# Stages merged, wide mixing matmuls, and inverse transforms that read x from its own tile

## The chip, the cores and the metric

The kernel runs on all 8 cores of one Trainium2 chip; each core has two of the sixteen images. The time is that of the slowest core, in device microseconds (us). Five engines work side by side: PE (matmul; PEld is its weight load), DVE (VectorE), ACT (ScalarE), POOL (GpSimd) and SP (SyncE, which issues transfers).

## The reference

An image is 256 x 256 pixels with 32 channels. Four layers follow each other, each x = x + f(norm(x)), the norm over 16 groups of two channels:

- layer 0: a cubic spline per channel (eight bases, weights W);
- layer 1: relu(spectral + x W + b). Spectral: a cosine transform along w and a Fourier transform along h, the lowest 32 x 32 modes, each mixed by its own complex 32 x 32 matrix R, and back;
- layer 2: a scan over rows, each relu(conv of 5 taps along w of (row + the row before it, as computed) + b);
- layer 3: gelu(spectral + x W + b) with a two-dimensional Fourier transform and 16 x 16 modes.

```python
u = mode_mix(R, low_modes(transform(x)))      # layers 1 and 3
x = x + act(inverse(u) + x @ W + b)           # relu, gelu
```

All is float32, apart from a part of the scan.

## The kernel before

Both images lie in SBUF for the whole program, in a tile X of 128 partitions by 16384 floats: partition = (four neighbouring pixels along w) x 32 channels, column = (image, h, j), with j = w / 4 from 0 to 63. A second tile of the same size, ARENA, is work space, and PS is the accumulator (PSUM) with eight banks of 512 floats a partition. The program is a list of stages. Each is an `nc.Block` in which every engine has its own list of instructions, tied by semaphores; at the end of a block all engines wait for each other. The order is load_images, first_norm, spline_layer, forward(1), mix(1), inverse(1), norm(2), scan, forward(3), mix(3), inverse(3).

**load_images** (L302). SP lands 32 tiles of image 0 (L291), PE transposes each (L298), ACT copies it to X (L346), DVE takes its statistics (L362). At the end SP and POOL issue the first pair of the spline's input tiles, `spline_fetch` (L557: transfers from X to ARENA, eight on each queue for a pair), after 31 of the 32 copies. **first_norm** (L481): DVE's chain (L445 to L466), two small matmuls (L474), a root on ACT (L479); meanwhile SP and POOL issue the second pair, and SP lands the first tiles of image 1. **spline_layer** (L561): for each of 32 pieces three clamps (DVE, L614), three squares (ACT, L685, into four buffers SQ) and 3 x 2 x 4 matmuls (PE, L710: four column strips of 32, 512 columns each).

**forward** (L745). Transforms and the norm's statistics; at its end 32 transposes (L878) turn the spectrum into eight banks, which ACT (five, L929) and DVE (three, L813) copy to SBUF, and 256 small matmuls (L895) give the modes. In layer 3 norm matmuls (L513) stand between the transposes at c = 12, 20 and 24, and ACT waits for `norm_chain_3` before its first copy.

**mix** (L935). The weights of 16 x 8 modes are one piece, 1 MB, fetched (L397) into five places; layer 1 has eight pieces, layer 3 two. For each mode and quarter `a` there is one matmul (L1036) with 32 columns of weights and 8 moving columns; a matmul in float32 has two records in the trace. DVE prepares the moving operand (L995), ACT and DVE take the results (L955, L956), DVE transposes them (L1003).

**inverse** (L1059). First `deal` spreads the mixed modes, then PE computes the waves (L1230: 32 rows of weights, 64 moving columns), the spectral part transformed along w, which `wave_out` (L1133 on DVE, a copy through L1268 on ACT) puts into MIXER. The image is then done in 64 chunks of two columns j, 16 chunks to a segment; the next segment's waves are computed in batches between the chunks. For a chunk PE has four matmuls (L1255) over all 128 rows: 64 rows hold W of the product with x, 64 rows the waves, whose moving operand is the table gh. Both operands are made ready beforehand: `spread_weights` (L1140) repeats W beside the waves in MIXER, POOL fills gh into four MOVING tiles (L1193), and `stage` (L1155 on POOL and DVE, L1268 on ACT) copies x of the chunk into MOVING. `columns(n)` of X are pairs of floats, one pair every 64 floats. In layer 1 DVE finishes the chunk (L1313, add bias, max) and takes the next norm's statistics (L1318). In layer 3 ACT does gelu (L1291), DVE adds it to x (L1310), and four chunks later PE transposes the result (L1215, full array), ACT copies it (L1268) and SP sends it out.

The order inside an engine is written out by hand, by the loops shown here; no planner is involved.

Of the kernel before, what the change touches and what calls it, by code (L numbers as in the profile page):

```python
# [12 lines left out]
P = 128  # L13
# [3 lines left out]
def build_program(nc, x, grid, spline_w, r_pack, w1t, b1, w2, b2, k_pack, w3, b3,  # L17
# [4 lines left out]
    ACT = mybir.ActivationFunctionType  # L22
# [6 lines left out]
    CH = 512  # L29
# [10 lines left out]
    with ctx:  # L40
# [240 lines left out]

        def x_tile(n):
            return X[:, n * CH:(n + 1) * CH]
# [18 lines left out]
        def load_images():  # L302

            turned, copied = S("turned"), S("tile_in_place")
            BANKS = 8

            with nc.Block() as block:
                @block.gpsimd
                def _(eng):
                    for t in (wc, vms):  # L310
                        eng.memset(t[:, :], 0.0).then_inc(c_cleared, 1)
                    for dst, src in const_loads:
                        eng.dma_start(dst, src).then_inc(c_loaded, 16)

                    eng.wait_ge(c_cleared, 2)
                    for dst, src in block_loads:
                        eng.dma_start(dst, src).then_inc(c_loaded, 16)
                    spline_places(eng)
                    eng.wait_ge(S("places_made"), 1)
                    eng.wait_ge(c_loaded, 16 * (len(const_loads) + len(block_loads)))  # L320
                    eng.wait_ge(copied, TILES - 1)
                    spline_fetch(eng, range(1), 1)

                @block.sync
                def _(eng):
                    for dst, src in knot_loads:
                        eng.dma_start(dst, src).then_inc(S("knots_loaded"), 16)
                    eng.dma_start(ident[:, :], c_ident).then_inc(S("ident_loaded"), 16)
                    for n in range(TILES):
                        land(eng, n)  # L330
                    eng.wait_ge(copied, TILES - 1)
                    spline_fetch(eng, range(1), 0)

                @block.tensor
                def _(eng):
                    eng.wait_ge(S("ident_loaded"), 16)
                    for n in range(TILES):
                        if n >= BANKS:
                            eng.wait_ge(copied, n - BANKS + 1)
                        turn_tile(eng, n, n % BANKS).then_inc(turned, 1)  # L340

                @block.scalar
                def _(eng):
                    for n in range(TILES):
                        eng.wait_ge(turned, n + 1)
                        eng.activation(x_tile(n), PS[:, n % BANKS, :], ACT.Copy).then_inc(copied, 1)  # L346

                @block.vector
                def _(eng):
                    tiles, links = iter(range(TILES)), iter(range(1000))  # L350

                    def every_second():

                        if next(links) % 2:
                            measure()

                    def measure():

                        n = next(tiles, None)
                        if n is not None:  # L360
                            eng.wait_ge(copied, n + 1)
                            eng.bn_stats(stats[:, n * 6:n * 6 + 6], x_tile(n))  # L362

                    for _ in range(FIRST_MEASURED):
                        measure()
                    spline_constants(eng, every_second)
                    for _ in range(TILES):
                        measure()
# [1307 lines left out]
```

## Time and profile before

| | us |
|---|---|
| median of three runs | 1165.06 (1164.66 to 1168.83) |
| profiled execution: time, span | 1162.31, 1160.5 |
| PE busy | 1025.6 (88%) |
| DVE busy | 891.8 (77%) |
| ACT busy | 820.3 (71%) |
| POOL busy | 569.0 (49%) |

The page gives one execution on its slowest core, 7. Busy shares are means over stages with different limits. The two lines below cut the span in 40 slices of 29 us: PE's busy tenths, and the clock granted to PE in tenths of full speed.

```profile
PE   5369999999999999954688899999999998579998
...
PEclk9779999999999999985798999999999998689999
```

Stages, by the first and last instruction in the timeline: load and norm to 63 us, spline to 449, forward 1 to 517.5, mix 1 517.8 to 553.5, inverse 1 553.7 to 662, norm 2 and scan to 979.4, forward 3 981 to 999, mix 3 to 1010.9, inverse 3 from 1011 to the end.

### The profile page before, as it was taken

The page shows a single profiled execution, that of the slowest core. Times are in us where ns is not written, and L with a number is a line of the kernel's source. Part 1 is how long each engine was busy: PE and PEld are TensorE (multiplying, and loading weights), DVE is VectorE, ACT ScalarE, POOL GpSimd, SP SyncE. Part 2 cuts the span into 40 slices and gives each one's busy share as a digit, 9 for nine tenths or more (in the row PEclk, how much of TensorE's full clock was granted, in tenths as well). Part 3 has the DMA queues.
Part 4 walks back from the last instruction along what each step waited for, and adds up shares of the span by engine and source line. Part 5 has one row for each costly group of instructions (what it writes and reads, how often), then busy time and mean ns, then how long its engine had stood idle before and what let it go on. Part 6 is the DMA issues. An engine that isn't in the chain of part 4 may idle for free. (4 is left out here: it accounts for less than half of the span.)

```text
span 1160.5 us, 24241 instructions; the slowest of 8 cores (1155.6 to 1160.5 us)
## 1 busy us (share of the span) xinstructions
PE 1025.6 (88%) x9858; PEld 519.3 (45%) x9858; DVE 891.8 (77%) x1567; ACT 820.3 (71%) x927; POOL 569.0 (49%) x676
## 2 busy tenths in 40 slices
PE   5369999999999999954688899999999998579998
PEld 4223233322222224744455555555555554456665
DVE  5669999998999998963879835555555556797787
ACT  3379999999999996631899544455544552388898
POOL 6224555655576640000878424444444444298674
PEclk9779999999999999985798999999999998689999
DMA  7778888777787862024000020000000000013334
GB/s 235 190 186 222 210 220 222 187 176 196 167 203 176 196 148 73 1 92 132 7 1 1 1 86 1 1 1 1 2 1 2 1 1 1 3 56 117 120 120 173
DMA packets 51870, 113.94 MB, mean 98 GB/s; under 512 B 13952, under 2 KB 14464, under 8 KB 51504
## 3 DMA queue, kind: packets, MB, share of 16 engines
q1 hardware_dynamic: 38640, 78.24, 24.0%
q0 software_dynamic: 13120, 34.16, 12.5%
q8 instruction: 78, 1.28, 0.4%
q14 instruction: 32, 0.26, 0.1%
HBM read 28.47 MB, written 16.78 MB: 39 GB/s over the span
## 5 line engine op out<-in xcount | busy, mean ns | idle before, releaser
L685 ACT ACTIVATE arena<-arena,spline_knots 128x2048 f32<-128x2048 f32 x192 | 367.1, 1998 | 14.9 <-DVE arena L614 14.9
L710 PE MATMUL ps<-arena,w_taps 128*32 128x512 f32 x3072 | 357.9, 600 | 18.2 <-ACT arena L685 16.0
L557 POOL DMA_DIRECT2D arena<-images x256 | 213.0, 840 | 192.5 <-DVE arena L614 165.6
L614 DVE TENSOR_SCALAR arena<-arena,spline_knots 128x2048 f32<-128x2048 f32 x192 | 256.5, 1342 | 25.7 <-PE ps L710 11.3
L1524 POOL TENSOR_TENSOR images<-images,arena 64x256 f32<-64x256 f32 (+1 forms) x192 | 133.5, 695 | 190.2 <-ACT arena L1497 180.1
L710 PEld LDWEIGHTS ps<-arena,w_taps 128*32 128x32 f32 x3072 | 88.8, 109 | 266.2 <-issue 174.6
L1465 DVE SCALAR_TENSOR_TENSOR arena<-ps,small,arena 128x128 f32<-128x128 f32 (+1 forms) x256 | 90.1, 352 | 128.2 <-PE ps L1585 127.6
L1585 PE MATMUL ps<-arena,w_taps 128*128 128x130 f32 (+1 forms) x1024 | 182.4, 301 | 2.5 <-DVE arena L1465 0.4
L1585 PEld LDWEIGHTS ps<-arena,w_taps 128*128 128x128 f32 x1024 | 133.4, 190 | 99.6 <-DVE arena L1465 99.6
L1155 POOL COPY arena<-images 64x512 f32<-64x512 f32 x128 | 156.6, 1256 | 38.2 <-PE ps L1255 37.2
L1497 ACT ACTIVATE arena<-ps,small 128x520 f32<-128x520 f32 x64 | 44.6, 697 | 152.9 <-DVE arena L1465 149.4
L1255 PE MATMUL ps<-arena 128*64 128x256 f32 x1024 | 138.6, 411 | 6.8 <-ACT arena L1268 5.4
L1572 PE MATMUL ps<-pad_cols,pad_rows 64*128 64x390 bf16 x456 | 112.7, 326 | 0.0
L1483 ACT ACTIVATE arena<-images,row_shift,row_scale 128x256 f32<-128x256 f32 x189 | 106.3, 595 | 5.0 <-PEq L522 4.1
L1268 ACT ACTIVATE arena<-images 64x512 f32<-64x512 f32 x96 | 99.1, 1084 | 1.3 <-PE ps L1255 1.0
L1268 ACT ACTIVATE arena<-ps 64x512 f32<-64x512 f32 (+1 forms) x108 | 89.3, 838 | 8.1 <-PE ps L1230 4.7
L1255 PEld LDWEIGHTS ps<-arena 128*64 128x64 f32 x1024 | 72.3, 145 | 46.5 <-issue 9.9
L1310 DVE TENSOR_TENSOR images<-images,arena 128x512 f32<-128x512 f32 x64 | 75.7, 1204 | 20.1 <-ACT arena L1291 20.1
L1313 DVE SCALAR_TENSOR_TENSOR images<-ps,small,images 128x512 f32<-128x512 f32 x64 | 50.8, 794 | 15.5 <-PE ps L1255 15.4
L1230 PE MATMUL ps<-w_inverse,spectrum_stage 32*64 32x64 f32 x1024 | 33.9, 300 | 29.3 <-ACT arena L1268 9.4
L298 PE MATMUL ps<-ident,images 128*128 128x128 f32 x256 | 45.2, 319 | 14.3 <-DMA images<-in_x 14.0
L1448 DVE STREAM_TRANSPOSE arena<-images 128x256 f32<-128x256 f32 x128 | 55.5, 434 | 0.3 <-POOL images L1524 0.3
(196 smaller groups left out, 1096.8 us busy)
## 6 DMA issues: line engine op xcount, KB each, us to landing
arena<-images SPq DMA_DIRECT2D x256, 128.0 KB, 4.5
arena<-images POOLq DMA_DIRECT2D x256, 128.0 KB, 4.6
images<-in_x SPq DMA_DIRECT2D x64, 256.0 KB, 6.2
out<-arena SPq DMA_DIRECT2D x64, 256.0 KB, 2.0
arena<-in_r_pack SPq DMA_DIRECT2D x8, 1024.0 KB, 6.8
arena<-in_k_pack SPq DMA_DIRECT2D x2, 1024.0 KB, 8.6
w_taps<-in_w SPq DMA_DIRECT2D x40, 4.0 KB, 1.7
w_forward<-in_c_dw POOLq DMA_DIRECT2D x1, 128.0 KB, 3.2
```

What stands on the lines that cost most here:

```text
L557: eng.dma_start(PAIR[k % 2][lane * C:(lane + 1) * C, q * 2 * SC:(q + 1) * 2 * SC], X[q * C:(q + 1) * C, k * 2 * SC:(k + 1) * 2 * SC])\
L614: eng.tensor_scalar(SQ[n % 4].rearrange("p (q n) -> p q n", q=Q), u, ktab[:, at + d:at + d + 1], ktab[:, at + 3 + d:at + 4 + d], ALU.max, ...
L685: eng.activation(SQ[n % 4], SQ[n % 4], ACT.Square, bias=ktab[:, at + 6 + d:at + 7 + d]).then_inc(squared, 1)
L710: last = eng.matmul(PS[q * C:(q + 1) * C, i % 3 * 2 + part, :], diag[:, at:at + C], SQ[n % 4][:, q * SC:(q + 1) * SC], start=(d == 0), sto ...
L1155: copy(MOVING[n % len(MOVING)][k][OF_X[k]], columns(n)[OF_X[k]].rearrange("p h j -> p j h")).then_inc(staged_at(k, n)[0], 1)
L1255: last = eng.matmul(bank(n)[OF_X[k], :, jj], MIXER[k][:, n % CPI * 2 + jj, :], MOVING[n % len(MOVING)][k][:, jj, :], start=True, stop=True)
L1268: return eng.activation(dst, src, ACT.Copy)
L1465: eng.scalar_tensor_tensor(v, product((h - 1) % H), bias_neg2[:, :], z, ALU.max, ALU.add)\
L1483: ins = eng.activation(dst, src, ACT.Identity, bias=row_shift[half, e:e + 1], scale=row_scale[half, e:e + 1])
L1524: return eng.tensor_tensor(x, x, r[half, parity, :, :, shift:shift + J], ALU.add)
L1572: eng.matmul(PS[:, 5, 0:6 * JS].rearrange("p (r b j) -> p r b j", r=3, b=B), pad_rows[:, :], pad_cols[:, :].rearrange("p (b j) -> p b j", ...
L1585: last = eng.matmul(product(h), w, v, start=(shift == 1 and d == 0), stop=(d == 1))
```

## The change

load_images, first_norm and spline_layer become one block. The first spline pair is fetched after 26 copies; matmuls that nobody reads (`keep_busy`) stand around the norm's matmuls on PE. In forward ACT copies six banks of eight in layer 1 and all in layer 3. Mixing has two matmuls per mode with 64 columns of weights and 16 moving columns (each quarter's product with the other quarter's columns is computed too and not read); the host packs the weights so that a piece is one run of 8 KB a partition; fillers stand between pieces. In the inverse, MOVING, `stage`, `spread_weights` and POOL's fills go. x enters by matmuls of its own, `add_x`, from `columns(n)` of X, in two quarters of the array (64 rows, 64 columns each), one chunk ahead; `add_waves` adds the waves' part in the other two quarters to the same bank, once `x_mixed` says that x of this chunk is in.

```diff
+        def keep_busy(eng, bank, times, cols=CH):
+            for _ in range(times):
+                eng.matmul(PS[:, bank, 0:cols], ident[:, :], X[:, 0:cols], start=True, stop=True)
...
-            eng.dma_start(PIECE[n % len(PIECE)].rearrange("p (a k i) -> p a k i", a=4, i=C), src)\
+            src = pack[i][:, part * KP * 4 * C:(part + 1) * KP * 4 * C]
+            eng.dma_start(PIECE[n % len(PIECE)], src).then_inc(piece_loaded(layer, n)[0], 16)
...
-        def spline_layer():
+        def load_and_spline():
...
                 @block.sync
                 def _(eng):
+                    load_sync(eng)                      # as before, but the first pair after copied 26
+                    spline_fetch(eng, range(1, 2), 0)
+                    for n in range(TILES, TILES + AHEAD // 2):
+                        land(eng, n)
...
                 @block.gpsimd
                 def _(eng):
-                    spline_fetch(eng, range(2, NSC // 2), 1)
+                    load_gpsimd(eng)
+                    eng.wait_ge(copied, TILES)
+                    spline_fetch(eng, range(1, NSC // 2), 1)
...
                 @block.vector
                 def _(eng):
+                    load_vector(eng)
+                    eng.wait_ge(S("first_measured"), 1)
+                    eng.wait_ge(S("places_made"), 1)
+                    eng.wait_ge(c_loaded, ALL_CONSTS)
+                    first_norm_vector(eng, 0, first_sums)
...
                 @block.scalar
                 def _(eng):
+                    load_scalar(eng)
+                    first_norm_scalar(eng, 0)
...
                 @block.tensor
                 def _(eng):
+                    load_tensor(eng)
+                    eng.wait_ge(c_loaded, ALL_CONSTS)
+                    eng.wait_ge(copied, TILES)
+                    keep_busy(eng, 7, 1)
+                    first_norm_tensor(eng, 0, first_sums, 0)
+                    keep_busy(eng, 7, 1)
+                    first_norm_tensor(eng, 0, first_sums, 1)
+                    keep_busy(eng, 7, 6)
...
-            turned_bank = (0, 1, 2, 4, 5, 6, 7, 3)
+            turned_bank = (0, 1, 2, 4, 5, 6, 7, 0)
+            BY_ACT = {1: 6, 3: 8}[layer]
...
-                        if layer == 3 and c in (12, 20, 24):
+                        if layer == 3 and c in (16, 24, 31):
...
-                            eng.wait_ge(S(f"norm_chain_{layer}"), NORM_LINKS[layer])
+                            eng.wait_ge(vt_a, acts_before + 1)
...
+                    keep_busy(eng, 5, 2 if layer == 1 else 1)       # end of forward
...
-                    else:
-                        eng.wait_ge(S("norm_chain_3"), 2)
-                    for b in range(5):
-                        if b == (0 if layer == 1 else 3):
+                    for b in range(BY_ACT):
+                        if b == (0 if layer == 1 else 6):
...
+                    keep_busy(eng, 5, 2 if layer == 1 else 1)       # start of mix
...
-                                for a in range(4):
-                                    last = eng.matmul(PS[a * C:(a + 1) * C, u, k * 8:(k + 1) * 8], w[:, a * KP + kk, :],
-                                                      stage[u][:, :, k * 4 + a], start=True, stop=True)
+                                for b in range(2):
+                                    last = eng.matmul(PS[b * 64:(b + 1) * 64, u, k * 16:(k + 1) * 16],
+                                                      w[:, (2 * kk + b) * 64:(2 * kk + b + 1) * 64],
+                                                      stage[u][:, :, k * 4 + 2 * b:k * 4 + 2 * b + 2],
+                                                      start=True, stop=True)
                             last.then_inc(S("pieces_mixed"), 1)
+                            if n + 1 < nchunk * parts:
+                                keep_busy(eng, 5, 1, 512)
+                    keep_busy(eng, 5, 2)
...
+                    keep_busy(eng, 7, 1)
                     eng.wait_ge(dealt, 4)
                     make_waves(range(WAVES), range(CG))
+                    keep_busy(eng, 7, 3)
+                    def add_x(n):
+                        if n >= NBANK:
+                            eng.wait_ge(psum_read, n - NBANK + 1)
+                        at = n // CPI * P
+                        for k in range(2):
+                            last = eng.matmul(bank(n)[OF_X[k]], wcs[OF_X[k], at + k * HALF:at + (k + 1) * HALF],
+                                              columns(n)[OF_X[k]], start=True, stop=False)
+                        last.then_inc(x_mixed, 1)
+                    def add_waves(n):
+                        s = n // PER_SEGMENT
+                        if n % PER_SEGMENT == 0:
+                            for k in range(2):
+                                eng.wait_ge(waves_out[k], (s + 1) * WAVES)
+                        eng.wait_ge(x_mixed, n + 1)
+                        for jj in range(2):
+                            for k in range(2):
+                                last = eng.matmul(bank(n)[OF_X[k], :, jj], MIXER[k][OF_WAVE[k], n % CPI * 2 + jj, :],
+                                                  gh[OF_WAVE[k], :], start=False, stop=(jj == 1))
+                        last.then_inc(summed, 1)
+                    for k in range(2):
+                        eng.wait_ge(waves_out[k], WAVES)
+                    add_x(0)
                     for n in range(CHUNKS):
                         if next_waves(n):
                             at = n % (2 * EVERY) // 2 * CG // 2
                             make_waves(next_waves(n), range(at, at + CG // 2))
-                        for jj in range(2):
-                            for k in range(2):
-                                last = eng.matmul(bank(n)[OF_X[k], :, jj], MIXER[k][:, n % CPI * 2 + jj, :],
-                                                  MOVING[n % len(MOVING)][k][:, jj, :], start=True, stop=True)
-                        last.then_inc(summed, 1)
+                        if n + 1 < CHUNKS:
+                            add_x(n + 1)
+                        add_waves(n)
                         if UNITS and n >= UNIT_LAG:
                             turn_out(n - UNIT_LAG)
```

## Rows read from the trace of the kernel before

**Rows 1.** Timeline, 36 to 68 us: start, length, engine, line, tiles, count [idle before, releaser]

```profile
39.36 5.44 DVE L362 BATCH_NORM_STATS2 stats<-images 128x6 f32<-128x512 f32 x9
40.00 20.86 SPq L557 DMA_DIRECT2D arena<-images  x16
...
51.70 1.02 DVE L445 BATCH_NORM_AGGREGATE small<-stats 128x2 f32<-128x192 f32 x1 [6.91 <-PEq L307]
...
57.35 0.36 DVE L466 TENSOR_TENSOR w_taps<-channel_eye,stats 128x192 f32<-128x192 f32 x1
...
63.40 5.12 DVE L614 TENSOR_SCALAR arena<-arena,spline_knots 128x2048 f32<-128x2048 f32 x4 [5.69 <-PEq L484]
...
66.84 1.94 PE L710 MATMUL ps<-arena,w_taps 128*32 128x512 f32 x8 [11.98 <-ACT arena L685]
```

**Rows 2.** Waits, 515 to 555 us: who waited for whom: us, times, longest

```profile
PE ps L1036 <- issue: 15.4, 7, 3.5
```

**Rows 3.** Timeline of the mixing of layer 1

```profile
520.27 2.52 PE L1036 MATMUL ps<-spectrum_stage,arena 128*32 128x8 f32 x171 [5.76 <-DVE spectrum_stage L995]
...
530.44 1.89 PE L1036 MATMUL ps<-arena 128*32 128x8 f32 x128 [2.22 <-issue]
...
552.07 1.41 DVE L1003 STREAM_TRANSPOSE arena<-arena 32x256 f32<-32x256 f32 x4
```

**Rows 4.** Groups by shape, 566 to 661.5 us: busy, mean ns, idle before, releasers

```profile
L1313 DVE SCALAR_TENSOR_TENSOR images<-ps,small,images 128x512 f32<-128x512 f32 x64 | 50.8, 794 | 15.5 <-PE ps L1255 15.4
L1318 DVE BATCH_NORM_STATS2 stats<-images 128x6 f32<-128x512 f32 x63 | 43.8, 696 | 0.0
```

**Rows 5.** Timeline: finishes of the inverse of layer 1, thirteen steps apart

```profile
643.56 0.78 DVE L1313 SCALAR_TENSOR_TENSOR images<-ps,small,images 128x512 f32<-128x512 f32 x1
...
660.31 0.76 DVE L1313 SCALAR_TENSOR_TENSOR images<-ps,small,images 128x512 f32<-128x512 f32 x1
```

**Rows 6.** Stretches: length, busy time (count) by engine, then clock, DMA share, GB/s

```profile
core 7: us, PE busy (x) PEld busy (x) DVE busy (x) ACT busy (x) POOL busy (x), PEclk, DMA share, GB/s
...
1036.00:1108.00 72.00, 68.81 (x648) 46.15 (x647) 58.88 (x57) 63.93 (x90) 60.14 (x40) 0.98 0.32 120
...
1021.60:1025.10 3.50, 3.48 (x20) 1.78 (x20) 2.18 (x2) 1.61 (x3) 3.38 (x3) 0.54 0.00 0
517.80:553.70 35.90, 15.23 (x1024) 14.47 (x1024) 16.01 (x64) 4.30 (x20) 0.00 (x0) 0.50 0.46 146
```

**Rows 7.** Timeline of PE in the inverse of layer 3

```profile
1073.05 1.21 PE L1230 MATMUL ps<-w_inverse,spectrum_stage 32*64 32x64 f32 x32 [0.57 <-ACT arena L1268]
1074.19 1.08 PE L1255 MATMUL ps<-arena 128*64 128x256 f32 x8
1075.21 0.85 PE L1215 MATMUL ps<-ident,images 128*128 128x128 f32 x4
...
1090.56 1.21 PE L1230 MATMUL ps<-w_inverse,spectrum_stage 32*64 32x64 f32 x32 [0.79 <-ACT arena L1268]
```

**Rows 8.** Timeline of PE at the start of the spline

```profile
77.64 5.36 PE L710 MATMUL ps<-arena,w_taps 128*32 128x512 f32 x48
```

**Rows 9.** Timeline: start of the inverse of layer 1

```profile
555.95 2.41 PE L1230 MATMUL ps<-w_inverse,spectrum_stage 32*64 32x64 f32 x128 [5.02 <-ACT spectrum_stage L1268]
558.24 3.67 ACT L1268 ACTIVATE arena<-ps 64x512 f32<-64x512 f32 x4 [2.34 <-PE ps L1230]
...
563.91 3.65 PE L1255 MATMUL ps<-arena 128*64 128x256 f32 x16
...
565.94 0.78 DVE L1313 SCALAR_TENSOR_TENSOR images<-ps,small,images 128x512 f32<-128x512 f32 x1 [3.36 <-PE ps L1255]
```

**Rows 10.** Groups by shape in the inverse of layer 3

```profile
L1291 ACT ACTIVATE arena<-ps,small 128x512 f32<-128x512 f32 x32 | 22.1, 690 | 6.9 <-PE ps L1255 6.5
...
L1268 ACT ACTIVATE arena<-ps 128x512 f32<-128x512 f32 x32 | 19.1, 596 | 0.9 <-PE ps L1215 0.4
L1268 ACT ACTIVATE arena<-images 64x512 f32<-64x512 f32 x17 | 18.5, 1087 | 0.1
```

**Rows 11.** Timeline: first spectrum copies of layer 3

```profile
985.01 1.58 ACT L929 ACTIVATE arena<-ps 128x512 f32<-128x512 f32 x3 [4.15 <-DVE small L410]
```

More of the change, by code:

```diff
@@ L300, in turn_tile @@
             return last
[L302 to L368, printed above, removed]
@@ new lines, in build_program, with load_gpsimd @@
+        turned, copied = S("turned"), S("tile_in_place")
+        BANKS = 8
+        ALL_CONSTS = 16 * (len(const_loads) + len(block_loads))
+        def load_gpsimd(eng):
+            for t in (wc, vms):
+                eng.memset(t[:, :], 0.0).then_inc(c_cleared, 1)
+            for dst, src in const_loads:
+                eng.dma_start(dst, src).then_inc(c_loaded, 16)
+            eng.wait_ge(c_cleared, 2)
+            for dst, src in block_loads:
+                eng.dma_start(dst, src).then_inc(c_loaded, 16)
+            spline_places(eng)
+            eng.wait_ge(S("places_made"), 1)
+            eng.wait_ge(c_loaded, 16 * (len(const_loads) + len(block_loads)))
+            eng.wait_ge(copied, 26)
+            spline_fetch(eng, range(1), 1)
@@ new lines, in load_sync, with load_tensor @@
+        def load_sync(eng):
+            for dst, src in knot_loads:
+                eng.dma_start(dst, src).then_inc(S("knots_loaded"), 16)
+            eng.dma_start(ident[:, :], c_ident).then_inc(S("ident_loaded"), 16)
+            for n in range(TILES):
+                land(eng, n)
+            eng.wait_ge(copied, 26)
+            spline_fetch(eng, range(1), 0)
+        def load_tensor(eng):
+            eng.wait_ge(S("ident_loaded"), 16)
+            for n in range(TILES):
+                if n >= BANKS:
+                    eng.wait_ge(copied, n - BANKS + 1)
+                turn_tile(eng, n, n % BANKS).then_inc(turned, 1)
@@ new lines, in load_scalar, with load_vector, every_second, measure @@
+        def load_scalar(eng):
+            for n in range(TILES):
+                eng.wait_ge(turned, n + 1)
+                eng.activation(x_tile(n), PS[:, n % BANKS, :], ACT.Copy).then_inc(copied, 1)
+        def load_vector(eng):
+            tiles, links = iter(range(TILES)), iter(range(1000))
+            def every_second():
+                if next(links) % 2:
+                    measure()
+            def measure():
+                n = next(tiles, None)
+                if n is not None:
+                    eng.wait_ge(copied, n + 1)
+                    last = eng.bn_stats(stats[:, n * 6:n * 6 + 6], x_tile(n))
+                    if n == TILES - 1:
+                        last.then_inc(S("first_measured"), 1)
+            for _ in range(FIRST_MEASURED):
+                measure()
+            spline_constants(eng, every_second)
+            for _ in range(TILES):
+                measure()
@@ L569, in spline_layer @@
             sums = [PS[:, 6 + n, 0:1] for n in range(2)]
+            first_sums = [PS[:, 4 + n, 0:1] for n in range(2)]
             NORM_AT = NSC // 2 - 4
@@ L810, in _ @@
                     norm_vector(eng, layer, sums)
-                    for b in range(5, 8):
+                    for b in range(BY_ACT, 8):
                         eng.wait_ge(vturn, before * 8 + b + 1)
@@ L1321, in _ @@
                         deal(eng.tensor_copy, g)
-                    for k in range(2):
-                        spread_weights(eng, k, 0)
                     for w in range(WAVES):
```

118 lines of the change are left out of this document (23 added, 95 removed).

## The prediction

> **What bounds the kernel now.** I read the busy shares and the clock row of the page first: PE is busy 88% of the span, so the question for each stage the change touches is whether PE, another engine or nobody is working at its edge. Then I went through those stages with the timeline, the waits, the groups of instructions and the table of stretches.
>
> Load, norm and start of the spline [rows 1]: the last statistics of VectorE (DVE) end at 39.36 + 5.44 = 44.80, and its next instruction, the aggregate of the norm, starts at 51.70. The norm's chain runs to 57.35 + 0.36 = 57.71, and the first clamp starts only at 63.40. In both gaps nothing computes: the row names no engine as releaser, only the sequencer, and between them the two gaps hold 6.90 + 5.69 = 12.6 us. They are stage boundaries, at which all engines wait for the slowest, and that is SyncE (SP) and GpSimd (POOL), which issue the L557 transfers (SP's stretch reaches from 40.00 to 60.86).
>
> Mixing of layer 1: PE waits 15.4 us in seven gaps for which no engine is named ("issue") [rows 2], the longest 3.5 us, and between them runs 128 records in 1.89 us [rows 3]. So each stretch of 128 matmul and 128 weight-load records is followed by an idle time of about its own length: instructions arrive too slowly, not data.
>
> Inverse of layer 1: DVE's finish (L1313, 794 ns) and its statistics (L1318, 696 ns) overlap a little, and DVE idles 15.5 us ahead of the finish, 15.4 of it behind PE's L1255 [rows 4]. Where DVE doesn't wait, finishes follow each other from 643.56 to 660.31 in 13 steps, 1.288 us each [rows 5].
>
> Inverse of layer 3: between 1036 and 1108 PE is busy 68.81 of 72 us at a clock of 0.98, so PE bounds it [rows 6]. The pattern of one chunk is L1255 and then L1215, from 1074.19 to the next at 1.80 us; between the two waves batches at 1073.05 and 1090.56 are eight chunks, two batches of 1.2 us and one bubble of 0.79 us behind ScalarE (ACT) [rows 7].
>
> **The change part by part**, on the profiled execution (1162.31 us; the median of the runs shown is 1165.06, 2.75 more).
>
> *One stage for load, norm and spline.* Both boundaries go. The aggregate can follow the last statistics, the clamp can follow the norm: 44.8 + 0.1 + 6.0 = 50.9 against 63.40, so -12.5. What could be late next: the first pair of spline tiles is now asked for after 26 copies instead of 31; it was issued from 40.00 on and goes out some 4 us earlier, while the clamp is 12 us earlier. By rows 1 eight POOL issues take 3.95 us from 40.59, so the issues are over at about 41, and the landing has about 9 us. The image landings which SP now queues behind the second pair are needed only in the spline. PE's added filler matmuls: L710's 48 records are 24 matmuls of 512 columns, always four side by side, in 5.36 us [rows 8], so four take 0.89 us, and one alone takes that too at the full clock of 2.4 GHz and about 1.8 at 1.2. Between the two norm matmuls DVE needs 1.5 us, so one filler there costs 0 to 0.9. Six after them are 5.4 to 10.7 us; the first square is due 3.4 us after the clamp [rows 1], and ACT has four buffers to fill at about 2 us each, so a PE late by 5 us is not felt. Bounds: -14 (the spline's first matmuls then run at the higher clock) and -9 (fetches late by 3.5). I take **-12.5**.
>
> *Forward of layer 1.* One spectrum copy moves from DVE to ACT (-0.6), two fillers after the last matmul may outlast DVE's copies by 0.6. The last transposed bank now takes the place of the first, whose copy is seven banks older. Zero, ±1.
>
> *Wide mixing.* Half as many matmuls, each 64 columns of weights wide and with 16 instead of 8 moving columns. A piece had 64 matmuls (128 records), now 32. If a record keeps its 14.8 ns [rows 3], a piece takes 0.95 us; if it takes twice that for its doubled columns, 1.9; the waves' matmuls with 64 columns of weights, 128 records in 2.41 us on eight parts of the array [rows 9], would give 18.8 ns, and four times that with only two parts, 4.8 us a piece. I take 1.9, that is the nearest row (the same columns in all, at the same clock). To each piece comes a change to the fillers' full-array shape and back (0.2, an estimate from what L1255's 1.02 us [rows 7] stand above L710's 0.89 [rows 8], and some more) and a filler of 0.9 to 1.8 (I take 1.25, some at either level: the clock was 0.50 throughout this stage [rows 6], but with half its time idle). With some 130 instead of 256 instructions in three microseconds I count the gaps as gone. 8 x 2.1 + 7 x 1.25 = 25.6 against 15.2 busy [rows 6] and 15.4 idle [rows 2], 30.6: **-5**. Ends: 8 x 5.0 + 7 x 1.8 = 52.6, +22; and on the other side the weights: pieces 5 to 7 are fetched only when pieces 0 to 2 are mixed, and the stage moves at most some 12 us forward. The tail after the last matmul (copies and transposes up to 552.07 + 1.41 [rows 3]) covers two of the closing fillers.
>
> *Inverse of layer 1.* Gone are ACT's and POOL's staging copies, the spread weights and the prepared waves operand. What decides is how long one chunk takes on PE. x needs two matmuls with 512 columns in two quarters of the array, the waves four with 256 in the other two. Each quarter then streams 512 columns, as one of the four strips of L710 does in 0.89 us [rows 8]; the waves batch at 555.95, 128 records in 2.41 us at half clock [rows 9], shows that row strips also run beside each other, as 64 matmuls of 64 columns by L710's price (0.89 / 512 a column, doubled for the clock) would take 14 us in a line and 7 in two column halves. I take 0.95 for a chunk, between 0.89 and the 1.02 of L1255 before [rows 7]. A segment of 16 chunks with its four waves batches of 1.2 needs 16 x 0.95 + 4.8 = 20.0 us of PE; DVE needs 16 x 1.288 = 20.6. So DVE bounds it, closely. The finishes ran from 565.94 [rows 9] to 660.31 [rows 5], 94.4 us for 63 steps; 63 x 1.288 = 81.1: **-13**. The start: L1140 leaves DVE but was not what the waves' copies waited for; three fillers (2.7 to 5.4) lie beside ACT's copies of 3.67 [rows 9], so -2 to +2, taken as 0. The new wait, for x of the same chunk, is on PE itself: x was issued a chunk ahead, but the waves, the next batch and the next x queue behind it. It costs nothing while x ends before the waves of the chunk before do. Ends: -9 with 1.06 a chunk, -15 with a better start.
>
> How fast PE reads x is in no row: pairs of floats, 256 bytes apart. ACT's copies of single floats at such a distance take 1087 ns against 596 for as many columns in a row [rows 10], 1.8 times; DVE, which reads and writes the same pairs in L1313, needs 794 ns for its 512 columns. I take the pairs as read at full rate, and the other end is a rival below. The Trainium skill (Advanced Engine Details and Errata, SBUF Cachelines) says that an SBUF line has 16 bytes and that two accesses in one line hide its latency. By that rule a pair is enough and the chunk takes what I say; ACT's 1087 ns fit the rule's other half, and no run here shows PE reading pairs at this distance.
>
> *Forward and mixing of layer 3.* ACT waited 4.15 us for DVE's aggregate before its first spectrum copy [rows 11], now it copies as banks are turned, and DVE's copies after the norm go; but PE's 32 transposes and norm matmuls stay: -0.7. Mixing: its last copies follow DVE's transposes, and one filler stands in the middle: -0.3, between -1.5 and +1.5. **-1**.
>
> *Inverse of layer 3.* PE stays the bound, now without staging. Per chunk 1.02 becomes 1.06 by the change from quarters to the full array for L1215 and back: 64 x 0.04 = +2.5 (0 to +5). The first 3.5 us ran at 0.54 [rows 6], where two chunks took 3.49 instead of 2.04: -1.4. DVE's spread at the start: -0.7. Half of six bubbles of 0.8, as ACT loses its 1087 ns copies: -2.4. Gelu (690 ns) has 3.6 us before its bank is wanted, though x asks for it a chunk earlier. **-2**, between -6 and +6.
>
> Sum: -12.5 - 5 - 13 - 1 - 2 = -33.5, so 1128.8 for the profiled execution, and with 2.75 a median of **1131**.
>
> **The rivals.**
>
> *A, x is slow (slower than before).* If PE reads the pairs at half the rate, or x doesn't run beside the waves, a chunk takes about 2 x 0.89 + 0.07 = 1.85 us. Layer 1: 48 x (1.85 + 0.30) + 16 x 1.85 = 133 instead of 81, +52; layer 3: 64 x 0.79 = +51. -33.5 + 103 = +69, a median of about 1234. It turns the sign from about 1.33 us a chunk on (48 x 0.34 + 64 x 0.27 = 34). For it: ACT's 1.8 times [rows 10]. Against: DVE's pairs, and the side-by-side strips [rows 8, 9]. Chance 0.08.
>
> *B, the queue holds the waves back.* If a short matmul issued behind a long one in another quarter can't end first, the waves' first half ends with x at 0.89 and the second half 0.45 later: 1.34 a chunk. Layer 1: 48 x 1.64 + 16 x 1.34 = 100 instead of 81, +19; layer 3: 64 x 0.28 = +18: a median of about 1168. Rows 8 and 9 show only matmuls of equal length side by side, so they leave it open. The Trainium skill (TensorE: Matmul & The Clock Gate, "What overlaps and what doesn't") states that matmuls start and end strictly in program order, which would make this rival the forecast; the trace agrees as far as equal lengths go. I weigh against it that x of the next chunk also has room to run on into the next waves, so that the delay need not add up. Chance 0.08.
>
> *C, mixing gains nothing.* Fillers at half clock and wider weight loads take 4 us a piece: about 0 to +5 instead of -5; a median of about 1138. For it: the clock is 0.50 there [rows 6]. Chance 0.11.
>
> *D, more than counted.* Mixing at 0.95 us a piece and full clock (-12), layer 3 without bubbles (-6): about 1120. Chance 0.10.
>
> **How the numbers follow.** The forecast keeps 0.63. Differences below 0.5% (5.8 us) can't be told from no change. Faster: forecast, C, D and 0.01 of B, 0.85; same: half of B, 0.04; slower: A and the other 0.03 of B, 0.11. The range 1110 to 1153 holds the forecast with the ends of its steps, C and nearly all of D; outside lie A, nearly all of B (0.07), and some 0.05 of mishaps and luck.
>
> **What would show it.** Load: the first clamp at about 51 and no idle time of DVE before the aggregate. Mixing: the PE gaps without a releaser gone, clock above 0.50, 25 us from first to last matmul. Inverse of layer 1: finishes 1.29 us apart from the first to the last, and the wait for PE gone; if PE's groups take 1.3 or more, B or A holds. Inverse of layer 3: 1.80 to 1.85 us from one chunk's L1215 to the next. The prediction is wrong if a chunk of the inverses takes PE more than 1.1 us, or the spline's first clamp waits for its fetched tiles.

## The result and the profile after

The changed kernel takes 1124.61 us (median; 1165.15 for the kernel before on the same chip). The ratio is 0.9653, with a 95% interval of 0.9639 to 0.9668: 40 us faster, where 34 were forecast. In some executions one die's cores run at a lower clock, whatever the kernel, and all times here leave such executions out. The profiled execution took 1124.61 us, with a span of 1122.8 on its slowest core, 0; rows of after are of that core where no other is named.

Where it went is best read by stages. Each number is the median over the eight cores of the time from one stage's first instruction to the next one's, in the two profiled executions (first clamp, first statistics of forward, first addition of mixing, first deal of the inverse, aggregate of the norm, and at the end ACT's last copy).

| stage | before | after | difference | forecast |
|---|---|---|---|---|
| start to first clamp | 62.5 | 51.5 | -11.0 | -12.5 |
| spline from there | 385.1 | 383.9 | -1.2 | in it |
| forward 1 | 69.2 | 68.9 | -0.3 | 0 |
| mixing 1 | 37.0 | 28.6 | -8.4 | -5 |
| inverse 1 | 108.0 | 95.8 | -12.2 | -13 |
| norm 2 and scan | 318.7 | 319.1 | +0.4 | 0 |
| forward 3 | 17.7 | 15.1 | -2.6 | -1, with the next |
| mixing 3 | 11.8 | 14.3 | +2.5 | |
| inverse 3 | 146.5 | 139.4 | -7.1 | -2 |

PE's busy tenths and granted clock on the page of after, to be laid beside the two lines of before: the dip of the clock at the mixing of layer 1 (the slice with 5) is gone, the one in layer 3 is still there.

```profile
PE   4699999999999999979899899999999998899998
...
PEclk9999999999999999999999999999999998799999
```

Some stretches of after, with the columns of [rows 6]: mixing 1, the chunks of inverse 3, part of mixing 3, and the time from the first spline fetch to the first clamp.

```profile
505.60:534.20 28.60, 27.13 (x534) 19.02 (x534) 16.03 (x64) 4.28 (x20) 0.00 (x0) 1.00 0.51 175
999.40:1112.00 112.60, 112.60 (x1220) 74.98 (x1216) 51.91 (x68) 83.62 (x125) 0.00 (x0) 1.00 0.35 132
967.80:977.00 9.20, 9.12 (x131) 7.54 (x131) 5.27 (x15) 2.60 (x24) 0.00 (x0) 0.51 0.01 2
35.00:51.50 16.50, 11.79 (x44) 5.75 (x44) 11.43 (x47) 5.38 (x9) 7.82 (x16) 1.00 0.95 233
```

In mixing 1 the clock is 1.00 where it was 0.50, and PE is busy 27.1 of 28.6 us, fillers included; in inverse 3 it is busy without a break, where [rows 6] had 68.8 of 72; mixing 3 ran at 0.51 on this core; and before the first clamp the DMA engines are busy 95% of the time.

The timeline from the last statistics to the first clamp, which answers [rows 1]:

```profile
37.28 5.44 DVE L365 BATCH_NORM_STATS2 stats<-images 128x6 f32<-128x512 f32 x9
...
42.75 1.02 DVE L449 BATCH_NORM_AGGREGATE small<-stats 128x2 f32<-128x192 f32 x1
...
47.98 0.36 DVE L470 TENSOR_TENSOR w_taps<-channel_eye,stats 128x192 f32<-128x192 f32 x1
...
51.57 5.12 DVE L604 TENSOR_SCALAR arena<-arena,spline_knots 128x2048 f32<-128x2048 f32 x4 [3.23 <-DMA arena<-images]
```

The aggregate now follows the statistics (37.28 + 5.44 = 42.72) at once. What is late next is the first clamp: the norm ends at 48.34 and the clamp at 51.57 follows a wait of 3.23 us for its fetched tiles. These are the issues of the first pair, eight on each queue:

```profile
35.34 10.40 SPq L534 DMA_DIRECT2D arena<-images  x8
35.93 3.96 POOL L534 DMA_DIRECT2D arena<-images  x8 [14.69 <-ACT images L349]
```

POOL is through at 39.89, SP only at 45.74.

One piece of mixing 1 and the fillers around it:

```profile
513.14 1.12 PE L285 MATMUL ps<-images,ident 128*128 128x512 f32 x2
...
514.20 2.04 PE L1039 MATMUL ps<-arena 128*64 128x16 f32 x64
...
516.17 1.12 PE L285 MATMUL ps<-images,ident 128*128 128x512 f32 x2
```

From one filler to the next are 3.03 us: 1.97 for 32 wide matmuls (64 records) and 1.06 for the filler. PE has no gap in between.

The groups of DVE in the chunks of inverse 1 (busy, mean ns, idle before), which answer [rows 4]: the wait for PE is down from 15.4 to 2.0 us, and DVE is busy 81.3 of 82.2 us.

```profile
L1282 DVE SCALAR_TENSOR_TENSOR images<-ps,small,images 128x512 f32<-128x512 f32 x63 | 48.5, 770 | 2.0 <-PE ps L1219 2.0
L1287 DVE BATCH_NORM_STATS2 stats<-images 128x6 f32<-128x512 f32 x64 | 43.3, 678 | 0.0
```

And two chunks of inverse 3 on PE, then a batch of waves, which answer [rows 7]: from one L1175 (the transposes out, L1215 of before) to the next are 1.81 us, as before (1.80); x (L1206) and the waves' part (L1219) start within 0.02 us of each other. The batch at 1054.05 has no idle time before it, nor has the next, at 1058.80.

```profile
1049.63 0.85 PE L1175 MATMUL ps<-ident,images 128*128 128x128 f32 x4
1050.42 0.66 PE L1206 MATMUL ps<-images,wc_scaled 64*64 64x512 f32 x2
1050.43 0.65 PE L1219 MATMUL ps<-h_inverse,arena 64*64 64x256 f32 x4
1050.90 0.59 PE L1206 MATMUL ps<-images,wc_scaled 64*64 64x512 f32 x1
...
1051.44 0.85 PE L1175 MATMUL ps<-ident,images 128*128 128x128 f32 x4
...
1054.05 1.20 PE L1190 MATMUL ps<-w_inverse,spectrum_stage 32*64 32x64 f32 x32
```

### The profile page after: what moved, and what is told of

Read it like the earlier page. It is cut to its first block and busy times, and to the rows that moved or that the text cites. A ratio compares the mean times of both kernels' runs of the same rounds, so it can differ in the third digit from the quotient of the medians.

```text
span 1122.8 us, 23671 instructions; the slowest of 8 cores (1116.7 to 1122.8 us)
## 1 busy us (share of the span) xinstructions
PE 1059.0 (94%) x9798; PEld 528.2 (47%) x9798; DVE 824.1 (73%) x1527; ACT 735.0 (65%) x835; POOL 374.4 (33%) x520
## 5 line engine op out<-in xcount | busy, mean ns | idle before, releaser
L677 ACT ACTIVATE arena<-arena,spline_knots 128x2048 f32<-128x2048 f32 x192 | 366.8, 1993 | 11.5 <-DVE arena L604 11.3
L1206 PE MATMUL ps<-images,wc_scaled 64*64 64x512 f32 x512 | 132.2, 619 | 3.9 <-DVE images L1282 2.0
L1219 PE MATMUL ps<-h_inverse,arena 64*64 64x256 f32 x1024 | 134.3, 390 | 0.1
L1279 DVE TENSOR_TENSOR images<-images,arena 128x512 f32<-128x512 f32 x64 | 46.5, 726 | 70.2 <-ACT arena L1260 69.6
L1219 PEld LDWEIGHTS ps<-h_inverse,arena 64*64 64x64 f32 x1024 | 61.5, 133 | 20.9 <-issue 0.7
L1260 ACT ACTIVATE arena<-ps,small 128x512 f32<-128x512 f32 x64 | 44.3, 692 | 34.4 <-PE ps L1219 34.0
L303 PE MATMUL ps<-ident,images 128*128 128x128 f32 x256 | 41.5, 295 | 18.5 <-DMA images<-in_x 18.1
L1175 PE MATMUL ps<-ident,images 128*128 128x128 f32 x256 | 53.9, 334 | 0.4 <-DVE images L1279 0.2
```

The costliest lines, as they stand in the source:

```text
L677: eng.activation(SQ[n % 4], SQ[n % 4], ACT.Square, bias=ktab[:, at + 6 + d:at + 7 + d]).then_inc(squared, 1)
L1175: last = eng.transpose(PS[:, TURN_BANK + v % 2, jj * P:(jj + 1) * P], x[:, group * 4 + jj, half * P:(half + 1) * P], ident[:, :])
L1206: last = eng.matmul(bank(n)[OF_X[k]], wcs[OF_X[k], at + k * HALF:at + (k + 1) * HALF], columns(n)[OF_X[k]], start=True, stop=False)
L1219: last = eng.matmul(bank(n)[OF_X[k], :, jj], MIXER[k][OF_WAVE[k], n % CPI * 2 + jj, :], gh[OF_WAVE[k], :], start=False, stop=(jj == 1))
```

## Experiments

Each kernel is the changed one with one edit. Times of a whole kernel are those of one profiled execution, unless a ratio stands beside them; times of a stage are medians over its eight cores; rows are of its slowest core where no other is named.

**Does PE's reading of x depend on the pairs?** x's matmuls read a column of single floats and then the other one:

```diff
-                            last = eng.matmul(bank(n)[OF_X[k]], wcs[...], columns(n)[OF_X[k]], start=True, stop=False)
+                            last = eng.matmul(bank(n)[OF_X[k]].rearrange("p h j -> p j h"), wcs[...],
+                                              columns(n)[OF_X[k]].rearrange("p h j -> p j h"), start=True, stop=False)
```

> The changed kernel, but x's matmuls of the inverses read the chunk's first column of single floats and then its second (each float 256 bytes from the next) instead of pairs. Theory 'pairs are what lets PE read at full rate': an x record of 512 columns gets longer than 0.44 us at full clock, by up to 1.8 times as ACT's copies did; a chunk of inverse 3 then takes 2.2 to 2.6 us instead of 1.81 and the two inverses together get 25 to 90 us longer. Theory 'PE reads any such stride at full rate': both inverses within 1 us of the changed kernel.

1223.2 us, 99 more: inverse 1 took 142.2 us, inverse 3 192.3. PE in inverse 3:

```profile
1081.09 1.07 PE L1206 MATMUL ps<-images,wc_scaled 64*64 64x512 f32 x2
1081.10 1.08 PE L1220 MATMUL ps<-h_inverse,arena 64*64 64x256 f32 x8
1081.98 1.03 PE L1206 MATMUL ps<-images,wc_scaled 64*64 64x512 f32 x2
```

x's second record starts 0.89 us after the first (1081.09 to 1081.98); in the changed kernel it was 0.48 (1050.42 to 1050.90 above). For contiguous columns it is 0.45 (two records in 0.89 us [rows 8]). So PE reads pairs at full rate or nearly so, and singles, 256 bytes apart, at half. The output is written in another order too, but the waves' records write every second float as well, and eight of them fit into the 1.08 us. The pairs decide; rival A's mechanism is real, and this kernel stays on its good side. This is what the Trainium skill (Advanced Engine Details and Errata, SBUF Cachelines) led one to expect, two accesses in a line of 16 bytes; the two rates here, 0.48 and 0.89 us for 512 columns, agree with it.

The same rows speak on rival B. x's two matmuls stand ahead of the waves' four in the program. The waves' eight records do not wait for x's second ones: by the ends in the trace, which are modelled, they are over at 1082.18, and x runs from 1081.98 to 1083.01. But ACT, whose gelu waits for these waves, goes on only behind x:

```profile
1083.15 0.69 ACT L1261 ACTIVATE arena<-ps,small 128x512 f32<-128x512 f32 x1 [2.50 <-PE ps L1220]
```

So ACT goes on 0.97 us after the waves' records end, and 0.14 after x's: the waves were reported as done only when x was. (In inverse 1 of the same run, on the same core, the waves' semaphore rose 0.09 us after x's in every chunk.) The Trainium skill (TensorE: Matmul & The Clock Gate, "What overlaps and what doesn't") has matmuls start and end strictly in program order; this wait agrees with it. B's premise holds, then. Its price does not: in the changed kernel x and waves are equally long, and the chunks of inverse 1 follow each other on PE by 0.87 to 0.93 us between wave batches, where B had 1.34.

**Do x and waves run side by side?**

```diff
-                        eng.wait_ge(x_mixed, n + 1)
+                        eng.wait_ge(x_mixed, min(n + 2, CHUNKS))
```

> The changed kernel, but the waves' matmuls of a chunk wait until x's matmuls of the next chunk are through, so that x and waves no longer run side by side. Theory 'x lies beside the waves and costs nothing': a chunk then takes 0.87 + 0.87 us and some latency, 1.9 to 2.1 on PE; inverse 1 goes from 96 to 130 to 150 us, inverse 3 from 139 to 200 to 215, the kernel to 1220 to 1260. Rival 'the array's quarters share the time anyway': less than 15 us more in all.

1214.88 us, 90 more; inverse 1 at 118.1, inverse 3 at 208.0. PE in inverse 3: x alone, then the waves' part alone, 1.14 and 1.01 us, each with the wait for the one before it, instead of 1.02 for both.

```profile
1084.40 1.08 PE L1206 MATMUL ps<-images,wc_scaled 64*64 64x512 f32 x4
1085.54 1.08 PE L1219 MATMUL ps<-h_inverse,arena 64*64 64x256 f32 x8
1086.55 0.85 PE L1175 MATMUL ps<-ident,images 128*128 128x128 f32 x4
```

Inverse 3 lost 69 us, as expected. Inverse 1 lost less than expected, 22 us and not 34 or more, since the edit does not hold x and waves apart there: without transposes between the chunks, x of the chunk after the next starts beside the waves (on the slowest core waves at 579.61, x at 579.64). Such a chunk took 1.21 us, less than DVE's 1.29, and the loss came with the wave batches. So the whole stayed below the 1220 expected, and what is shown is inverse 3: lying beside each other is worth 69 us there.

**What does mixing gain from, fewer instructions or the clock?** First without fillers between the pieces, then with the narrow matmuls of before and the fillers.

```diff
-                            if n + 1 < nchunk * parts:
-                                keep_busy(eng, 5, 1, 512)
```

> The changed kernel without the filler matmul between two pieces of the mixing, in both layers. Theory 'the gain of mixing is fewer instructions, the fillers only cost': mixing of layer 1 takes 28.6 - 7 x 1.06 = about 21 us, a piece still 1.97 us. Rival 'the fillers keep the clock up and the wide matmuls need it': the granted clock falls to 0.5 within the stage, a piece takes 3.5 us as it did on the core that had a clock of 0.5 in layer 3, and mixing takes 28 to 34 us.

1126.87 us. Mixing 1 took 31.2 us (28.6 with fillers), and PE never waits for instructions, but look at the records:

```profile
508.12 4.76 PE L1039 MATMUL ps<-spectrum_stage,arena 128*64 128x16 f32 x128 [0.52 <-DVE spectrum_stage L997]
512.71 7.00 PE L1039 MATMUL ps<-arena 128*64 128x16 f32 x128
```
```profile
507.00:537.00 30.00, 29.48 (x518) 26.31 (x516) 14.72 (x57) 4.29 (x20) 0.00 (x0) 0.56 0.44 153
```

The first two pieces take 4.6 us; then each pair (128 records, the next begins at 519.54) takes 6.83, 3.4 a piece: the clock has fallen, its mean over this stretch is 0.56. The rival holds. The fillers cost 7.4 us and give back more. (Mixing 3 took 12.2 us instead of 14.3; whether leaving them out helped there is not shown, as the same layer-3 code took 12.6 to 15.1 in other executions.)

```diff
-                                for b in range(2):
-                                    last = eng.matmul(PS[b * 64:(b + 1) * 64, u, k * 16:(k + 1) * 16], ...)
+                                for a in range(4):
+                                    at = kk * 4 * C + a * C
+                                    last = eng.matmul(PS[a * C:(a + 1) * C, u, k * 8:(k + 1) * 8], w[:, at:at + C],
+                                                      stage[u][:, :, k * 4 + a], start=True, stop=True)
...                                                   # the results are read from their places of before
```

> The changed kernel with the four narrow matmuls per mode of before (32 columns of weights, 8 moving columns), the fillers between the pieces kept. Theory 'instructions arrive too slowly': gaps without a releaser come back, 256 instructions of a piece need about 3.4 us whatever the clock, and mixing of layer 1 takes 31 to 36 us. Rival 'it was the clock': at full clock a piece takes 1 to 1.9 us with no gaps, and mixing takes 20 to 28 us. Layer 3: mixing at 11 to 12.5 us against a median of 14.3 over the cores, if its loss comes from the wide matmuls at the lower clock.

1131.12 us; mixing 1 36.2 us, mixing 3 11.1. The first piece, then the second's rest with its filler and the third, and the wait:

```profile
508.90 1.26 PE L1044 MATMUL ps<-spectrum_stage,arena 128*32 128x8 f32 x128 [0.52 <-DVE spectrum_stage L1000]
...
513.79 1.67 PE L1044 MATMUL ps<-spectrum_stage,arena 128*32 128x8 f32 x109 [2.29 <-issue]
515.40 2.08 PE L285 MATMUL ps<-images,ident 128*128 128x512 f32 x2
517.40 1.95 PE L1044 MATMUL ps<-arena 128*32 128x8 f32 x128
```
```profile
PE ps L1044 <- issue: 7.4, 5, 2.3
```

At full clock a narrow piece of 128 records takes 1.20 us (508.90, to the filler at 510.10), less than the wide one's 1.97. But the next piece stops after some records and goes on 2.29 us later, with no releaser. So the gaps belong to the narrow form: they come back with fillers, and with the new packing of the weights, which this kernel keeps. Some of the fillers (2.08 us) ran at the lower clock again (0.71 from 508 to 543 us), so that the 8 us to the changed kernel are gaps and clock together, and no run separates them. The wide matmuls are not cheaper on PE: at 2.4 GHz 1.97 against 1.20 us a piece, at 1.2 GHz 3.5 against 1.9. What they save are the gaps, with half as many instructions; that instructions arrive too slowly is the reading of gaps without a releaser, and no row shows their arrival.

**How long must a filler be, and is the narrow form better in layer 3?**

```diff
-                                keep_busy(eng, 5, 1, 512)
+                                keep_busy(eng, 5, 1, 256 if layer == 1 else 512)
+        # and the narrow matmuls of the experiment above where layer == 3
```

> The changed kernel with fillers of 256 instead of 512 columns between the pieces of layer 1, and the four narrow matmuls per mode in layer 3 (filler of 512 columns kept there). Theory 'the filler's length is all cost as long as the clock stays up, and layer 3 loses only by wide matmuls at the lower clock': mixing of layer 1 25 to 25.5 us instead of 28.6 at a clock of 1.0, mixing of layer 3 11 to 12 instead of 14.3, the kernel 1118 to 1120. Rival 'half a filler does not hold the clock': pieces of layer 1 at 3.5 us, mixing there 30 us or more.

1132.74 us. Layer 3: 11.3 us on the median core. Layer 1: 25.9 us on one core, 29 to 40 on the other seven. On five of these seven a gap came first, as on core 4:

```profile
518.50 0.53 PE L1048 MATMUL ps<-spectrum_stage,arena 128*64 128x16 f32 x12
519.74 1.70 PE L1048 MATMUL ps<-spectrum_stage,arena 128*64 128x16 f32 x52 [0.70 <-issue]
...
522.20 3.60 PE L1048 MATMUL ps<-spectrum_stage,arena 128*64 128x16 f32 x64
```
```profile
508.00:519.00 11.00, 10.91 (x276) 9.41 (x276) 4.49 (x22) 1.73 (x8) 0.00 (x0) 1.00 0.89 278
519.00:535.00 16.00, 15.30 (x252) 13.33 (x250) 6.85 (x24) 1.71 (x8) 0.00 (x0) 0.59 0.16 65
```

Four pieces go at 1.97 us and full clock. Then, at 519.0, PE has no instructions for 0.70 us; the rest of that piece still runs at full clock, and the next ones take 3.5. While that gap comes the DMA engines are 89% busy with weights; that the instructions wait behind them is argued, not shown. On the other two, cores 3 and 7, the clock fell without any gap, on core 3 from the second piece on:

```profile
512.72 3.53 PE L1048 MATMUL ps<-spectrum_stage,arena 128*64 128x16 f32 x64
```

So the rival holds: half a filler did not hold the clock, and on five cores the fall came behind a gap, which the rival did not name. The full filler can meet that gap too: in the execution with ACT's copies (below) core 3 had it at 519.6, for 0.88 us, and mixed in 39.5 us. In the seven profiled executions with full fillers in layer 1 that was one core of 56; the others took 28.6 to 29.1 us.

**What made the bubbles of inverse 3?**

```diff
                         if layer == 3:
+                            if n % 2 and n + 2 < CHUNKS:
+                                at = (10240, 11264, 14336, 15360)[n // 2 % 4]
+                                copy(ARENA[OF_X[0], at:at + CH].rearrange("p (j h) -> p j h", j=2),
+                                     columns(n + 2)[OF_X[0]].rearrange("p h j -> p j h"))
                             eng.wait_ge(summed, n + 1)
```

> The changed kernel; in the inverse of layer 3 ACT again copies x of every second chunk (64 rows, 512 single floats, about 1.08 us) ahead of its gelu, to a place that nobody reads. Theory 'the bubbles of 0.6 to 0.8 us ahead of the waves were ACT's copies, which made its wave copies late': they come back, six of them, and inverse 3 goes from 139.4 to 143 to 146 us. Rival 'they came from DVE and POOL, which disturbed each other's copies and adds': inverse 3 stays within 1 us.

1141.86 us, but on its slowest core 11 of them come from the gap in mixing 1 (above) and not from the edit; inverse 3 took 147.6 on the median core, more than either theory said. The bubble is back, here on core 0, as a row of PE, as the total of its waits from 1000 to 1120 us, and in two stretches of 10 us:

```profile
1058.85 1.21 PE L1190 MATMUL ps<-w_inverse,spectrum_stage 32*64 32x64 f32 x32 [0.80 <-ACT arena L1243]
```
```profile
PE ps L1190 <- ACT arena L1243: 4.4, 5, 1.1
```
```profile
1070.00:1080.00 10.00, 9.20 (x102) 6.10 (x105) 4.40 (x6) 9.48 (x14) 0.00 (x0) 0.94 0.33 124
1080.00:1090.00 10.00, 10.00 (x108) 6.23 (x102) 3.39 (x5) 8.04 (x11) 0.00 (x0) 0.89 0.31 115
```

4.4 us are the bubbles. ACT is up to 95% busy again, and the rest of the 8.2 us goes with stretches at a lower clock, these at 0.94 and 0.89 and two before 1020 us at 0.87 and 0.97, where the changed kernel had 1.00 over all its chunks. ACT's copies alone are enough for all that inverse 3 gained; how much DVE and POOL added before can't be told from it.

**Is the first clamp late because the second pair is fetched beside the first?**

```diff
                     load_sync(eng)
+                    for queue in range(2):
+                        eng.wait_ge(S(f"spread_{queue}_0"), 128)     # the same on POOL, in place of copied, TILES
                     spline_fetch(eng, range(1, 2), 0)
```

> The changed kernel, but SP and POOL issue the second pair of the spline's input tiles only when the first has landed. Theory 'the second pair's transfers share the DMA engines with the first and hold it up': the first clamp comes at 48.5 to 49.5 us instead of 51.5, and the spline does not get longer. Rival 'the first pair is late behind the last image tiles': first clamp at 51 or later, and the spline may get longer by the later second pair.

1126.3 us. The first clamp came at 49.4 us (51.5), but the spline took 388.1 (383.9). DVE's waits for fetched tiles, in this kernel and in the changed one:

```profile
DVE arena L607 <- DMA arena<-images: 11.9, 9, 5.4
```
```profile
DVE arena L604 <- DMA arena<-images: 9.7, 11, 3.2
```

The theory is right on the first clamp, which now waits for nothing, and wrong on the spline. Of the 9.7 us of the changed kernel 3.2 lie ahead of the first clamp; of the 11.9 none do, the second pair is 1.3 us late and the third, issued behind it, 5.4. That the transfers can only be moved, with the DMA engines at 95%, is argued.

**The better version**: narrow matmuls in layer 3 alone, beside the changed kernel once more, both timed in five rounds.

> The changed kernel with the four narrow matmuls per mode in layer 3 alone; layer 1 as changed. Theory 'in layer 3, where some cores mix at a clock of 0.5, the wide matmuls lose what they gain in layer 1': mixing of layer 3 at 11.0 to 11.6 us on every core, where the changed kernel had 11.7 to 15.3; the inverse after it may start at a lower clock and lose up to 1 us. The kernel 1122 to 1123, that is 1.5 to 2.5 us less than the changed kernel. Rival 'what mixing gains, the next stage gives back': within 0.7 us of it.

> The changed kernel unchanged, on the same chip as the run beside it: 1124 to 1125.

1122.09 us (ratio 0.9627, 0.9612 to 0.9643) against 1124.70 (0.9650, 0.9635 to 0.9664). Mixing 3 took 10.9 to 11.3 us on all eight cores, against 11.7 to 15.3 in the changed kernel beside it, and inverse 3 gave 0.3 us back (139.7). The intervals overlap, but the stage shows where the 2.6 us are. Wide in layer 3 on cores 0 and 4 of the changed kernel, with core 4's clock, and then the narrow form:

```profile
967.88 3.54 PE L1039 MATMUL ps<-spectrum_stage,arena 128*64 128x16 f32 x64 [1.11 <-DVE spectrum_stage L997]
```
```profile
965.34 2.04 PE L1039 MATMUL ps<-spectrum_stage,arena 128*64 128x16 f32 x64 [0.16 <-DVE spectrum_stage L997]
```
```profile
965.30:970.50 5.20, 5.16 (x131) 4.35 (x132) 4.22 (x12) 2.64 (x25) 0.00 (x0) 1.00 0.01 3
```
```profile
967.01 1.26 PE L1044 MATMUL ps<-spectrum_stage,arena 128*32 128x8 f32 x128 [1.11 <-DVE spectrum_stage L1000]
...
969.25 0.86 PE L1044 MATMUL ps<-arena 128*32 128x8 f32 x81
971.23 0.59 PE L1044 MATMUL ps<-arena 128*32 128x8 f32 x47 [1.12 <-issue]
```

Where the clock is 0.51 a wide piece takes 3.5 us, where it is 1.00 1.97; the narrow one takes 1.19 and, in the second piece, waits 1.12 us for instructions.

## Why the prediction was right, and where it was not

The direction and most of the size came from the right places: the two boundaries, the gaps of mixing 1, DVE as the bound of inverse 1, PE as that of inverse 3. The boundaries were not put back in a run; for them the rows alone speak. By its own steps:

- *Load.* The chain took 5.6 us after the last statistics, as said. The first pair was the step that failed. Its issues were taken from POOL's eight (3.95 us, "over at about 41"), but SP's eight took 10.4 and ended at 45.74; they had taken 9.2 in the kernel before, from 40.00 to 49.21. The tiles were in at 51.57. Holding the second pair back brought the first clamp 2.1 us forward, so part of the delay is its transfers; the rest is not settled. A first clamp that waits for its tiles was one of the prediction's own signs of being wrong, and it came; the bound of -9 held it. The spline got 1.2 us shorter, for which no run has the cause.
- *Mixing 1.* The wide piece was taken at 1.9 us and measured 1.97, which is luck: "the same columns in all, at the same clock" would have been 3.5 us at the clock of before, and that the clock would rise to 1.00 for the whole stage was not in the sum. The term for fillers (1.25) was 1.06, all at full clock, and the 0.2 for changing shape is inside the 1.97: from the first to the last matmul of mixing 23.3 us, not 25.6. The other 1 us of the miss is the base: the sum set out from core 7, whose 30.7 us there were below the median of 31.6.
- *Inverse 1.* A chunk of 0.95 forecast; x's first records follow each other on PE by 0.87 to 0.93 us between wave batches, and DVE is busy 81.3 of 82.2 us, so it bounds it as said. -12.2 for -13.
- *Forward and mixing 3.* -0.1 for -1, as the sum of -2.6 and +2.5. The first was sized too small: the matmuls for the modes began 7.8 us into forward 3 instead of 10.8. The second missed that wide matmuls at the lower clock cost 3.5 us a piece. That the sum is near is luck.
- *Inverse 3.* Mis-sized by 5 us. The change of shape was put at +0.04 a chunk and was 0.01, so +2.5 was nearly 0. The bubbles were put at half of 4.8 us; nearly all went: PE's idle time between the first and the last transpose fell from 4.6 to 0.4 us on the median core. And five of eight cores had 3.4 us at the lower clock there before, none after, which the sum did not count. The start gave 1.6 of the 2.1 forecast.

Of the rivals, A was decided by the singles (99 us) and the serial run (69 us in inverse 3): its mechanism holds, its condition does not. B's premise holds with singles, where the waves are not done before x; its price of 1.34 us a chunk is refuted by the 0.87 to 0.93. C named the clock, and the run without fillers shows it fall to 3.4 us a piece, though with a smaller loss than C had. D's larger gain of inverse 3 (-6) came true.

## What to carry to other kernels

When an operand is read in place, keep two neighbouring floats together: PE took pairs at nearly full rate and singles at half (0.48 and 0.89 us for 512 columns), so a staging copy was needless. Fewer, wider matmuls helped where a gap without a releaser stood between equal stretches of records, and part of their gain hung on the clock staying up; where it may fall, the narrow form can be the cheaper one. After a boundary goes, look at what the transfers do in the time that it had covered, and time the issues of the slowest queue.

## What the runs showed of the hardware beyond the forecast

- A record with 64 columns of weights and 16 moving columns took 31 ns at 2.4 GHz (1.97 us for 64) and 55 ns at 1.2 (3.5 us); one with 32 and 8 took 9.4 (1.20 us for 128) and 14.8.
- Matmuls issued later, in other quarters of the array, were reported as done only behind an earlier, longer one: with singles ACT, waiting for them, started 0.97 us after the end of their records (1083.15 and 1082.18). The end of a PE record in the trace is modelled, and did not tell when its result could be read.
- DVE's addition in inverse 3 took 1.20 us a chunk before and 0.73 after, with the same operands. With ACT's copies put back it stayed at 0.73, so they are not the cause; whether POOL's copies beside it were, no run shows.
- A gap of 0.7 us in PE's instructions with half fillers, and one of 0.88 with full ones, was followed by pieces at half the clock until the end of the stage; with half fillers the clock also fell without a gap.
